# First weight product in two halves of the nodes, degrees as one row turned back, and two pads in the on-chip memory

**Trace summary.** How to read it: one execution, slowest core, us unless ns; L and a number is a source line. 1 busy time by engine, 2 the same in 40 slices (tenths; PEclk the granted TensorE clock), 3 DMA queues, 4 the chain that set the end, 5 groups by cost and what they waited for, 6 DMA issues and landing times.

```text
span 847.4 us, 13138 instructions
## 1 busy us (share of the span) xinstructions
PE 814.9 (96%) x4162; PEld 622.9 (74%) x4163; DVE 556.5 (66%) x1222; ACT 397.6 (47%) x646; POOL 277.7 (33%) x296
## 2 busy tenths in 40 slices
PE   4999889999999999999999999999999999999998
PEld 2666556677677779778787787787777967688786
DVE  6999897868869685576667475774676676720210
ACT  3999885445545523355433365133662235531200
POOL 4000006245362127602256422357012634442200
PEclk9999998999999999999999999999999999999999
DMA  7989966544715346573463746447536777030100
GB/s 165 197 207 227 261 156 154 143 145 134 202 49 127 129 103 178 139 173 115 109 161 98 180 99 185 100 137 181 126 112 145 197 207 194 26 100 0 51 13 38
DMA packets 60656, 115.78 MB, mean 137 GB/s; under 512 B 4521, under 2 KB 5105, under 8 KB 60597
## 3 DMA queue, kind: packets, MB, share of 16 engines
q1 hardware_dynamic: 43412, 81.33, 42.2%
q10 hardware_dynamic: 17184, 33.69, 12.1%
HBM read 107.67 MB, written 7.34 MB: 136 GB/s over the span
## 4 chain that ended last, share of the span: by engine, by line
PE 67%; DVE 5%; ACT 1%; issue 1%; DVEq 0%
PE ring L2063 26%; PE ring L1777 19%; PE ring L2370 5%; PE ring L1795 5%; PE mix_ps L1806 4%; PE ring L2357 3%; PE ring L2298 1%; PE ring L2299 1%; DVE stats L1201 1%; PE ring L2252 1%; PE ring L2253 1%; PE ring L2257 1%; DVE xl L1574 1%; PE ring L2329 1%; DVE yp L1512 1%
## 5 line engine op out<-in xcount | busy, mean ns | idle before, releaser
L697 POOL TENSOR_TENSOR wl<-wraw,wh 128x512 fp32r<-128x512 f32 x140 | 180.5, 1319 | 269.4 <-ACT wh L803 255.5
L706 POOL TENSOR_TENSOR rstd<-ve,half 128x1 f32<-128x1 f32 x48 | 26.9, 560 | 215.4 <-DVE ve L1206 215.0
L1879 PE MATMUL ring<-ohs,ohd 128*128 128x512 f32 x312 | 78.2, 404 | 1.7 <-DVE ohs L1379 1.7
L1879 PEld LDWEIGHTS ring<-ohs,ohd 128*128 128x128 f32 x312 | 59.0, 193 | 25.5 <-issue 12.9
L1357 DVE SCALAR_TENSOR_TENSOR ohd<-iota,dstT,vals 128x256 fp32r x156 | 69.3, 477 | 5.9 <-PE ring L1879 3.9
L803 ACT ACTIVATE wh<-wraw 128x2048 fp32r<-128x2048 f32 x35 | 66.8, 1910 | 7.3 <-DMA wraw<-in_L_gnn_root 4.8
L828 ACT ACTIVATE yT_h<-ring 128x512 fp32r<-128x512 f32 x32 | 18.4, 598 | 96.6 <-PE ring L1795 96.6
L852 ACT ACTIVATE ohs<-iota,minus_srcT 128x512 fp32r<-128x512 f32 x78 | 52.4, 714 | 11.8 <-issue 5.9
L1188 DVE TENSOR_TENSOR PT_l<-ring,PT_h 128x512 fp32r<-128x512 f32 x64 | 39.6, 681 | 16.1 <-ACT PT_h L828 16.1
L1806 PE MATMUL mix_ps<-quad,att_shift 120*32 120x512 f32 x384 | 47.3, 604 | 0.4 <-DMA quad<-in_L_gnn_basis 0.4
L828 ACT ACTIVATE qk_h<-ring,bias_columns 128x512 fp32r<-128x512 f32 x32 | 22.1, 690 | 51.7 <-PE ring L1777 43.6
(11 more groups left out here) (387 smaller groups left out, 2147.9 us busy)
## 6 DMA issues: line engine op xcount, KB each, us to landing
quad<-in_L_gnn_basis SPq DMA_DIRECT2D x60, 960.0 KB, 11.3
wraw<-in_L_gnn_m_w ACTq DMA_DIRECT2D x8, 1024.0 KB, 6.4
mix_scratch<-mixed SPq DMA_DIRECT2D x128, 32.0 KB
wraw<-in_L_gnn_wv ACTq DMA_DIRECT2D x4, 1024.0 KB, 9.1
wraw<-in_L_gnn_wq ACTq DMA_DIRECT2D x4, 1024.0 KB, 5.5
wraw<-in_L_gnn_wk ACTq DMA_DIRECT2D x4, 1024.0 KB, 5.9
wraw<-in_L_gnn_wo ACTq DMA_DIRECT2D x4, 1024.0 KB, 7.0
wraw<-mix_scratch ACTq DMA_DIRECT2D x4, 1024.0 KB, 6.0
```

The costliest lines, as they stand in the source:

```text
L697: last = g.tensor_tensor(wl[s][:, k, :], wraw[s][:, k, :], wh[s][:, k, :].bitcast(F32), ALU.subtract)
L1879: last = te.matmul(ring[:, banks[b], :], ohd[:, s, b, :], ohs[:, s, :], start=False, stop=False)
```

**Starting point.**

| measure | before |
|---|---|
| time, median of 3 runs | 850.07 us (849.86 to 852.39) |
| time of the profiled execution | 849.46 us |
| span of the profiled execution | 847.4 us |
| TensorE (PE) busy | 814.9 us, 96% |
| VectorE (DVE) busy | 556.5 us, 66% |
| ScalarE (ACT) busy | 397.6 us, 47% |
| GpSimd (POOL) busy | 277.7 us, 33% |
| span of the profiled core from 157 to 220 us: PE busy | 63.00 of 63.00 us |
| DMA, mean over the span | 137 GB/s |
| TensorE's longest wait for a DMA (`mask<-in_L_gnn_basis`) | 2.5 us, once |

**Computes.**

```python
h = jnp.maximum(_layernorm(x, axis=-1), 0.0)          # the block's input
A = zeros(512, 512).at[src, dst].add(edge_weight)     # 16384 edges
deg = jnp.sum(A, axis=1)
dinv = jnp.where(deg > 0, deg ** (-0.5), 0.0)
A_norm = dinv[:, None] * A * dinv[None, :]
for l in range(2):
    h = A_norm @ h
    h = h @ W_gcn[l] + b_gcn[l]
    h = leaky_relu(h @ W_mlp[l] + b_mlp[l], 0.01)
x = x + h
```

**Patch.** Four things change.

1. The high-part products of the first weight are made for 256 nodes at a time. Those of nodes 0 to 255 need only the first two turned tiles: the first of them is made before the last tile is turned, and a group of `mix_group` is moved between the second and the third turned tile. ScalarE makes the high part of turned tile 1 before row tile 2.
2. The degrees are made as one row, `ones[:, 0:2]` against the four tiles of `Araw` (2 x 512), copied by VectorE and turned back by four small transposes, in place of sixteen products that give two columns each. The row is made before the low-part products, the transposes after the first two of the four tiles of them; VectorE takes tiles `V` 0 and 1 before it takes the degrees.
3. The banks of the ring for the later stages are turned on by one, since there is one tile more.
4. `ahead_of_rows` (128 bytes in each partition) is put ahead of `x`, and `ahead_of_groups` (160 bytes) ahead of `quad`. With them `x`, `mask` and what follows, and `quad`, the weights and what follows, begin at multiples of 256 bytes; before, `x` began 128 bytes and `quad` 32 bytes short of one.

```diff
-        n0_names = ([("T", t) for t in range(4)] + ["vecs", "deg"] + [("V", m) for m in range(4)] + ["dinv", "z1", "c0"]
+        n0_names = ([("T", t) for t in range(4)] + ["vecs", "degr"] + [("V", m) for m in range(2)] + ["deg"]
+                   + [("V", m) for m in range(2, 4)] + ["dinv", "z1", "c0"]
...
+        blocks_turned = turned + n1_last.n
+        n2.banks = {n: (j + blocks_turned) % RING for n, j in n2.at.items()}
...
-        n3.banks = {n: (j + n2.n) % RING for n, j in n3.at.items()}
+        n3.banks = {n: (j + blocks_turned + n2.n) % RING for n, j in n3.at.items()}
...
+        sb("ahead_of_rows", [P, 32])
         x = sb("x", [P, NT, D])
...
+        sb("ahead_of_groups", [P, 40])
         quad = sb("quad", [P, QSLOTS, ROWS_IN_GROUP, D])
...
             layer_turned(0)
+            layer_turned(1)
             layer_rows(2)
-            layer_turned(1)
             layer_rows(3)
...
+            degrees = slope[0:2, 0, :]
+            ready(n0, n0.base, "degr")
+            v.tensor_copy(degrees, bank(n0, "degr")[0:2, :]).then_inc(tile_taken, 1)
+            for m in range(2):
+                low_of(("V", m), hb_l[1][:, m, :], hb_h[1][:, m, :])
             ready(n0, n0.base, "deg")
             v.tensor_copy(dg[:, 0, :], bank(n0, "deg")[:, 0:2 * NT:2]).then_inc(tile_taken, 1)
...
-            for m in range(KT):
+            for m in range(2, KT):
                 low_of(("V", m), hb_l[1][:, m, :], hb_h[1][:, m, :])
...
-            for t in range(NT):
+            def input_turned(t):
                 pe.wait_ge(h0_hi, t + 1)
                 transposes(begin(n0, B, ("T", t)), [cols(xn0, t, k) for k in range(KT)]).then_inc(tile_ready, 1)
+
+            s = slot(0)
+            first_outs = {}
+
+            def first_highs(m, half):
+
+                c = slice(half * NODES // 2, (half + 1) * NODES // 2)
+                if half == 0:
+                    first_outs[m] = begin(n0, B, ("V", m))
+                for k in range(KT):
+                    te.matmul(first_outs[m][:, c], cols(wh[s], k, m), hb_h[0][:, k, c], start=half + k == 0, stop=False)
+                    te.matmul(first_outs[m][:, c], cols(wh[s], k, m), hb_l[0][:, k, c], start=False, stop=False)
+
+            def first_lows(m):
+                for k in range(KT):
+                    last = te.matmul(first_outs[m], cols(wl[s], k, m), hb_h[0][:, k, :], start=False, stop=k == KT - 1)
+                last.then_inc(tile_ready, 1)
+
+            input_turned(0)
+            input_turned(1)
+            mix_groups(1)
+            input_turned(2)
+            pe.wait_ge(weight_hi, 1)
+            taken(n0, B, ("T", 1))
+            first_highs(0, 0)
+            input_turned(3)
+            first_highs(1, 0)
             pe.wait_ge(small_loaded, 16 * SMALL)
             te.transpose(begin(n0, B, "vecs")[:, 0:VEC_ROWS], vec_rows[:], ident[0:VEC_ROWS, 0:VEC_ROWS]).then_inc(tile_ready, 1)
-            mix_groups(1)
-            s = slot(0)
-            pe.wait_ge(weight_hi, 1)
+            first_highs(2, 0)
+            first_highs(3, 0)
+            taken(n0, B, ("T", NT - 1))
+            for m in range(KT):
+                first_highs(m, 1)
             pe.wait_ge(half_act, EVICTS * (HALVES + 1))
             pe.wait_ge(half_dve, EVICTS * (HALVES + 1))
-            taken(n0, B, ("T", NT - 1))
-            for m in range(KT):
-                out = begin(n0, B, ("V", m))
-                for k in range(KT):
-                    te.matmul(out, cols(wh[s], k, m), hb_h[0][:, k, :], start=k == 0, stop=False)
-                    te.matmul(out, cols(wh[s], k, m), hb_l[0][:, k, :], start=False, stop=False)
+            multiply(begin(n0, B, "degr")[0:2, :], [(ones[:, 0:2], Araw[:, m, :]) for m in range(NT)]).then_inc(tile_ready, 1)
+            pe.wait_ge(weight_lo, 1)
+            for m in range(2):
+                first_lows(m)
+            taken(n0, B, "degr")
             out = begin(n0, B, "deg")
             for j in range(NT):
-                last = multiply(out[:, 2 * j:2 * j + 2], [(cols(Araw, m, j), ones[:, 0:2]) for m in range(NT)])
+                last = te.transpose(out[:, 2 * j:2 * j + 2], slope[0:2, 0, j * P:(j + 1) * P], ident[0:2, 0:2])
             last.then_inc(tile_ready, 1)
-            pe.wait_ge(weight_lo, 1)
-            for m in range(KT):
-                out = ring[:, n0.bank(("V", m)), :]
-                for k in range(KT):
-                    last = te.matmul(out, cols(wl[s], k, m), hb_h[0][:, k, :], start=False, stop=k == KT - 1)
-                last.then_inc(tile_ready, 1)
+            for m in range(2, KT):
+                first_lows(m)
             pe.wait_ge(deg_step, 2 + NT)
             out = begin(n0, B, "dinv")
```

**After the run.** About level: a run takes 0.43% less time than it did.

| | before | after |
|---|---|---|
| time, median | 848.02 us (10 runs, 844.48 to 852.39) | 844.43 us (10 runs, 841.84 to 846.32) |
| time of the profiled execution | 849.46 us | 846.32 us |
| its span | 847.4 us | 844.3 us |

The ratio is 0.9957, with a 95% interval of 0.9939 to 0.9976: the change wins 3.6 us, between 2.0 and 5.2. The median of before was 850.07 us over the first three runs and is 848.02 us over all ten; 2.05 us of the distance between forecast and measurement is only that.

The account below looks back on a forecast made before the run. TensorE was taken as the bound (busy 31.15 of 35 us, clock 0.90). A sum of 3.0 us, cut by a new wait to 0.9, plus 0.5 for pads, gave 848.7 us, 8 times in 10 between 846.2 and 850.8.

Parts of the forecast that it names:

- Earlier start of the high-part products: First weight's high-part products: start about 2 us earlier, end near 141.6 instead of 143.09 us, 1.5 us won.
- The degrees cost the same as a row: Making the degrees: four wide products take about 3.8 us, where 32 narrow records took 3.5 us; cost hardly changes.
- The clock behind the wide row: Sixteen low-part products behind the degrees: 5.4 us could become 3.6 at a better clock, up to 1.8 us won.
- A new wait for the diagonal tiles: Ahead of the dinv tile: TensorE idles 1.9 us, from near 149.2 to near 151.1 us, leaving 0.9 us won.
- The pads: Buffer starts moved by padding: 0.5 us won, by estimate, as TensorE waits little for DMAs.
- The likeliest outcome by its chances: Time of the whole kernel: within 0.3% of before, chance 0.66; faster by over 0.3% had 0.26, slower 0.08.

**Why the prediction was right in its direction and wrong in its size.**

**Main cause of the measured outcome.** The change wins 3.6 us (2.0 to 5.2), and it is two gains of about the same size by their medians. The two pads alone, in the old order of work, win 1.7 us (0.5 to 3.0). The new order alone, without pads, wins 1.4 us (-0.1 to 2.9), by way of the earlier start of the high-part products: from the first turned tile to the degrees TensorE takes 11.3 us instead of 12.86 at the same clock, or instead of 14.0 in two of seven traces of the old order, where the clock fell. Had the clock never fallen in the old order, the new one would win nothing here: the one trace of the kernel before that kept its clock took 20.12 us from the first turned tile to the dinv tile, against 20.87 in the changed kernel; the two others took 22.80 and 21.72.

**Earlier start of the high-part products, forecast 1.5 us: right.** At full clock on both sides 1.52 us is measured (12.86 to 11.34). The first pair of traces shows 2.6 (13.95 to 11.34), since before ran its first six products at half clock. Both parts of it are needed: with the mixing group moved from the wait for the third turned tile to behind the first halves, 1.18 of the 1.52 us were gone. The group's move alone, without the split, was not measured.

**The degrees cost the same as a row: right.** 3.8 us were forecast, 3.52 measured, against 3.49 for the narrow products.

**The clock behind the wide row, forecast up to 1.8 us: the mechanism right, the sum too large.** With the wide row the clock stayed at 1.00 through the low-part products in all three traces that have it. With narrow products it fell in seven of eight, also where TensorE had worked without a gap before, and averaged over a run it was 1.000 in 27 of 32 runs with the wide row and in 4 of 109 with narrow products. The low-part products with their small turns take 4.5 us (143.06 to 147.55) against 5.4 in the first trace: 0.9 us. The Trainium skill, page "TensorE: Matmul & The Clock Gate", section "HAM oscillation — how this bites in real kernels", tells of waits for DMAs between bursts that let the clock be halved. The traces agree in kind: in the kernel before it fell to 0.50 behind a wait of 2.45 us for a DMA, and with the new order and no pads to 0.52 behind the wait of 1.51 us for the diagonal tiles. But the changed kernel with the same wait of 1.51 us stayed at 1.00, and behind the narrow products it fell with no wait ahead.

**A new wait for the diagonal tiles, forecast 1.9 us: right in kind, 1.51 us measured.** With it the new way from the degrees to the dinv tile takes 9.53 us, and the way with narrow products 9.05 us on the mean of its eight traces (five of 8.85, two of 10.4, one of 7.26). So the degrees' part gives no gain here: what the clock returns, the wait takes. With the degrees put back to narrow products the kernel took 844.88 us, against 844.43 with all of the change, which is the same within the uncertainty.

**The pads, counted at 0.5 us because TensorE waits little for DMAs: this step failed.** They measured 1.7 us. The forecast looked at the one wait of 2.5 us in the table, called it little, and didn't ask how near the other loads were to being late. With pads the weights landed in 12 to 13 us in four traces of five (15.1 in the fifth), without them in 15.6 to 19.7 in four traces with the loads in the same order, and the load queue took 39.9 to 40.6% of the span instead of 41.8 to 42.8% for the same 81.33 MB. The Trainium skill, page "DMA: Bandwidth & Descriptors", section "How a descriptor splits into AXI transactions", says that a descriptor is split into transactions of 256 bytes, each of which must start at a multiple of 256 bytes to be read, so that one of 576 bytes that starts elsewhere makes four of them instead of three. The queue's share agrees in direction; here it is the buffer written to that moved. Some of the gain's path is seen: TensorE waited 3.2 and 1.3 us for late groups in two of three traces of before, and in none of the six padded ones. Such a wait costs more than itself: behind the one of 2.45 us the clock was 0.72 on the mean from 98 to 104 us. In the new order the pads also go with a steadier clock: without them, averaged over a run, it was below 1.000 in five of twelve runs, which took 2.1 us more on the mean, and with them in none of twenty. But that this is the whole path isn't shown: with the weights' loads moved out of the way and no pads, the products waited for no load in the trace, though the group landed only just in time (12.0 us), and the time was that of before (847.48 against 847.46 us). The rest of the path stays open.

**The level.** The forecast of 848.7 us stood on a median of 850.07, from three runs; ten runs gave 848.02. Of the 4.3 us by which the forecast was too high, 2.05 are that, and of the other 2.2 the pads are 1.2. The last 1.0 is half the new order, which won 1.4 us alone where 0.9 were forecast, and half what the two gains measured apart (3.1 us) lack of the whole; neither half is clear of the uncertainty. The likeliest outcome by its chances, a change within 0.3%, did not come: 0.43% is measured, between 0.24 and 0.61.

**What to carry to other kernels.**

Look at where buffers that DMAs fill begin; moving them to multiples of 256 bytes cost 288 bytes in each partition here and won 0.2% of a kernel whose table showed hardly any wait for a DMA. Judge the placement of small work by the wait that it fills: with one mixing group of 1 us out of the gap, most of what the new split of the product had won was gone. And before a term is taken from TensorE's pace in one trace, ask which clock it ran at: the stretch from the narrow degrees to the dinv tile took 7.26, 8.85 or 10.4 us with the same instructions.

**What the hardware showed that was not expected.**

- Sixteen narrow fp32 products (32 records of two columns) bring the granted clock from 1.00 to about 0.5 while TensorE is busy all the time, in seven of eight traces; four wide ones of the same 3.5 us never did, in three.
- The same wait of 1.51 us was followed by half clock in one trace and not in two others; the fall cost 2.0 us. By the clock averaged over a run it came in up to five of twelve runs without pads and in none of twenty with them.
- A late load can cost more than the wait. Behind a wait of 2.45 us TensorE ran at 0.50, four products taking 1.92 instead of 1.20 us. A weight that landed in 8.6 instead of 5.6 to 7.4 us held up ScalarE, then VectorE, then TensorE for 3.08 us, again with the clock at 0.50 behind it, and the rest of the kernel took 2.1 to 3.0 us more than in six other traces.
- One kernel's two traces can differ by several us with the same instructions. The start of the edges' stage alone lay between 15.5 and 17.6 us, with the landing of four tiny loads; where it was early without pads, TensorE waited for later groups and lost part of it again.
